# Two of a tile's four expert units evicted by VectorE instead of one

### What does this kernel compute?

```python
x = x + tanh(g_xattn) * xattn(layernorm(x), ctx)
h = layernorm(x)
top_val, top_idx = top_k(softmax(h @ Wg), 2)
top_w = top_val / (sum(top_val) + 1e-09)
x_experts = einsum('btd,edm->btem', h, We)          # all 8 experts
x = x + tanh(g_ffn) * sum(take(x_experts, top_idx) * top_w)
```

### What was edited?

VectorE takes out units 0 and 2 of a tile (in the last tile still all four), ScalarE units 1 and 3 into a buffer of four slices instead of six. GpSimd sums four slices with a 512-wide and a 256-wide addition, where it had five operations a tile with the addition to `xt`, and now does all of it in `finish`, which stands at the place of the next tile's unit 0.

```diff
     def by_dve(t, u):
-        return u == 0 or t == NT - 1
+        return u % 2 == 0 or t == NT - 1
...
-        o_act = [sb(f"o_act{p}", [P, E - 2, D]) for p in range(2)]
+        o_act = [sb(f"o_act{p}", [P, E // 2, D]) for p in range(2)]
...
-                        ins = act.activation(o_act[t % 2][:, 2 * (u - 1) + j, :], ...
+                        ins = act.activation(o_act[t % 2][:, u - 1 + j, :], ...
...
             def slot(s, place):
                 for t, u in units(s, place):
                     link = 4 * t
-                    if u == 3 and t < NT - 1:
-                        pool.wait_ge(s_unit_act, 3 * t + 2)
-                        wait(pool, s_o, t)
-                        pair = o_act[t % 2][:, 0:4, :].rearrange("l (u j) d -> l u j d", j=2)
-                        pool.tensor_tensor(o_pair[:, :, :], pair[:, :, 0, :], pair[:, :, 1, :], ALU.add).then_inc(s_o_pair, 1)
-                        pool.wait_ge(s_o_pair, link + 1)
-                        pool.tensor_tensor(o_pair[:, 0, :], o_pair[:, 0, :], o_pair[:, 1, :], ALU.add).then_inc(s_o_pair, 1)
                     if u == 0 and t > 0:
                         finish(t - 1)
 
             def finish(t):
-                link = 4 * t
-                pool.wait_ge(s_unit_act, 3 * t + 3)
+                link = 2 * t
+                pool.wait_ge(s_unit_act, 2 * t + 2)
+                wait(pool, s_o, t)
+                pair = o_act[t % 2][:, :, :].rearrange("l (u j) d -> l u j d", j=2)
+                pool.tensor_tensor(o_pair[:, :, :], pair[:, :, 0, :], pair[:, :, 1, :], ALU.add).then_inc(s_o_pair, 1)
+                pool.wait_ge(s_o_pair, link + 1)
+                pool.tensor_tensor(o_pair[:, 0, :], o_pair[:, 0, :], o_pair[:, 1, :], ALU.add).then_inc(s_o_pair, 1)
                 pool.wait_ge(s_o_pair, link + 2)
-                pool.tensor_tensor(o_pair[:, 1, :], o_act[t % 2][:, 4, :], o_act[t % 2][:, 5, :], ALU.add).then_inc(s_o_pair, 1)
-                pool.wait_ge(s_o_pair, link + 3)
-                pool.tensor_tensor(o_pair[:, 0, :], o_pair[:, 0, :], o_pair[:, 1, :], ALU.add).then_inc(s_o_pair, 1)
-                pool.wait_ge(s_o_pair, link + 4)
-                pool.wait_ge(s_o_dve, 2 * (t + 1))
+                pool.wait_ge(s_o_dve, 4 * (t + 1))
                 pool.tensor_tensor(xt[t % TR][:, :], xt[t % TR][:, :], o_pair[:, 0, :], ALU.add).then_inc(s_o, 1)
```

More of the change, by code:

```diff
@@ L506, in slot @@
                     for j in range(2):
-                        ins = act.activation(o_act[t % 2][:, 2 * (u - 1) + j, :], bank_m[n % 3][:, j * D:(j + 1) * D], ACT.Copy,
+                        ins = act.activation(o_act[t % 2][:, u - 1 + j, :], bank_m[n % 3][:, j * D:(j + 1) * D], ACT.Copy,
                                              scale=w8[:, t, 2 * u + j:2 * u + j + 1])
```

### What did one profiled run look like?

One profiled execution on the slowest core, in us unless ns is written; L12 is line 12 of the kernel. 1 busy time (PEld: TensorE's weight loads), 2 busy tenths in 40 slices (PEclk: granted clock), 3 DMA queues, 4 the chain that ended last, 5 costly groups with the idle time before them and its releaser, 6 DMA issues.

```text
span 381.0 us, 7475 instructions
## 1 busy us (share of the span) xinstructions
PE 363.5 (95%) x2092; PEld 304.6 (80%) x2092; DVE 297.3 (78%) x1090; ACT 214.0 (56%) x598; POOL 227.1 (60%) x285
## 2 busy tenths in 40 slices
PE   7569799999999999999999999999999999999996
PEld 6457578888888888888888888888888888888884
DVE  2558899999876899887776778996676998776676
ACT  3747556555655666566466556754656557544350
POOL 2345544947574657647565646829645667556584
PEclk9859999999999999999999999999999999999999
DMA  6965623334323324332333332332423222100000
GB/s 190 261 170 172 199 81 106 120 106 115 124 88 109 116 78 127 93 120 95 107 105 91 94 122 83 112 112 79 140 65 114 88 90 75 61 26 28 26 28 28
DMA packets 29016, 39.48 MB, mean 104 GB/s; under 512 B 2832, under 2 KB 24848, under 8 KB 28976
## 3 DMA queue, kind: packets, MB, share of 16 engines
q1 hardware_dynamic: 28688, 38.74, 34.3%
q10 hardware_dynamic: 288, 0.28, 0.2%
HBM read 31.67 MB, written 3.67 MB: 93 GB/s over the span
## 4 chain that ended last, share of the span: by engine, by line
PE 84%; DVE 5%; DMA 3%; issue 3%; ACT 2%; POOL 1%; SPq 1%; DVEq 0%; ACTq 0%; POOLq 0%
PE bank_m L364 40%; PE bank_q L364 10%; PE bank_h L420 10%; PE bank_s L431 9%; PE bank_q L467 6%; DMA wqv<-in_W_qv 3%; PE bank_t L488 3%; PE bank_t L440 2%; PE bank_t L402 2%; PE bank_er L411 1%; DVE xt L617 1%; PE bank_er L445 1%; POOL wexp_lo L809 1%; DVE h L705 1%; DVE hc_junk L744 1%
## 5 line engine op out<-in xcount | busy, mean ns | idle before, releaser
L507 ACT ACTIVATE o_act<-bank_m,w 128x256 f32<-128x256 f32 x162 | 67.9, 470 | 58.3 <-PE bank_m L364 58.0
L364 PE MATMUL bank_m<-wexp_hi,hT_hi 128*128 128x512 f32 x224 | 91.3, 408 | 0.0
L364 PE MATMUL bank_m<-wexp_lo,hT_hi 128*128 128x512 f32 x224 | 88.5, 395 | 0.0
L364 PE MATMUL bank_m<-wexp_hi,hT_lo 128*128 128x512 f32 x224 | 88.5, 395 | 0.0
L809 POOL TENSOR_TENSOR f_lo<-f,f_hi 128x224 fp32r<-128x224 f32 x32 | 21.7, 677 | 56.1 <-ACT f_hi L590 56.1
L431 PE MATMUL bank_s<-cT,qT 128*112 128x375 f32 x128 | 47.4, 493 | 7.6 <-issue 6.0
L364 PEld LDWEIGHTS bank_m<-wexp_lo,hT_hi 128*128 128x128 f32 x224 | 42.1, 188 | 10.2
L420 PE MATMUL bank_h<-aT,c_in 125*128 125x112 f32 x384 | 48.1, 275 | 0.8 <-DMA c_in<-in_ctx 0.8
L364 PEld LDWEIGHTS bank_m<-wexp_hi,hT_hi 128*128 128x128 f32 x224 | 42.2, 188 | 7.5
L364 PEld LDWEIGHTS bank_m<-wexp_hi,hT_lo 128*128 128x128 f32 x224 | 42.3, 189 | 7.3
L420 PEld LDWEIGHTS bank_h<-aT,c_in 125*128 125x128 f32 x384 | 45.4, 192 | 1.0 <-ACT aT L544 1.0
(11 more groups left out here) (93 smaller groups left out, 835.8 us busy)
## 6 DMA issues: line engine op xcount, KB each, us to landing
cT<-in_ctx_t SPq DMA_DIRECT2D x32, 375.0 KB, 3.9
c_in<-in_ctx SPq DMA_DIRECT2D x32, 375.0 KB
x_in<-in_x SPq DMA_DIRECT2D x32, 112.0 KB, 2.3
out_x<-xt SPq DMA_DIRECT2D x28, 128.0 KB, 3.1
wexp<-in_We SPq DMA_DIRECT2D x8, 256.0 KB, 4.5
wqv<-in_W_qv SPq DMA_DIRECT2D x1, 1024.0 KB, 12.9
xt<-x SPq DMA_DIRECT2D x8, 112.0 KB, 2.2
xt<-x SPq DMA_DIRECT2D x8, 96.0 KB, 2.1
```

The source lines that it names most:

```text
L364: mm = pe.matmul(dst, lhs[a], rhs[b], start=first and n == 0, stop=last and n == 2)
L507: ins = act.activation(o_act[t % 2][:, 2 * (u - 1) + j, :], bank_m[n % 3][:, j * D:(j + 1) * D], ACT.Copy, scale=w8[:, t, 2 * u + j:2 * u ...
```

### What were the times without the change?

| | before |
|---|---|
| median of 3 runs | 384.16 us (384.08 to 384.7) |
| profiled execution: its own time | 382.76 us |
| profiled execution: span | 381.0 us |
| PE busy | 363.5 us (95%) |
| VectorE (DVE) busy | 297.3 us (78%) |
| ScalarE (ACT) busy | 214.0 us (56%) |
| GpSimd (POOL) busy | 227.1 us (60%) |
| mean granted TensorE clock | 0.987 of full speed |

### What was expected?

The prediction took TensorE to bound the kernel where the change acts, and added one cost, 7 x 0.19 = 1.3 us for GpSimd's longer finish: 384.16 + 1.3 = 385.5 us, between 383.6 and 388.3 us.

### What happened to the run time?

Slower: a run takes 0.98% more time than it did.

The changed kernel takes 387.64 us (median of 7 runs, 386.47 to 388.71) against 384.08 us for the kernel before (7 runs, 382.66 to 385.52): a ratio of 1.0098, 95% interval 1.0068 to 1.0128. It is slower by 3.56 us.

A forecast was written before the change was run, and what follows sets the result against it.

The forecast's parts named there:

- one term, 1.3 us for a longer finish of GpSimd: Ahead of the transposes: finish grows by about 0.54 us, overrunning its room by 0.19 us some seven times, 1.3 us.
- work taken from ScalarE or GpSimd in the middle cannot shorten the kernel, and only a new wait of TensorE can lengthen it: In the 50 us from 180 us TensorE is busy throughout and bounds the kernel, against 36.99 us of VectorE work.
- VectorE stays below TensorE, though with less room for being late: In the 50 us from 180 us: VectorE had 13 us free, of which about 4 fill up.
- at best, the tail gives back 0.8 us of TensorE's idle time: Last 51 us: lighter GpSimd shortens TensorE's idling by at most about 0.8 us, giving 383.4 us; faster by over 0.2%: 0.16.
- a finish of GpSimd longer by 0.54 us overruns the 0.35 us of room ahead of the transposes by 0.19 us: First unit in a step's third place: the 1,437 ns sum replaces the 895 ns one, delaying the power h needs.
- The other way that was weighed: ScalarE, freed of the third unit, hands over earlier, so finish starts sooner and no wait arises; faster by over 0.2%: 0.16.
- there are seven such places, 1.3 us: u = 0 lies in the third place in two of eight steps, some seven times: 7 x 0.19 = 1.3 us.

### Why was the prediction right in its direction and its range, and too small in size?

**What the loss is.** The changed kernel took 387.64 us against 384.08 us, 3.56 us more, and 2.95 us of it arise in the tail, between the start of the last batch's similarity products and TensorE's last product (52.35 us against 49.40 us). There TensorE waits 1.42 us for the PSUM bank of unit 2 of tile 24 and 1.05 us for the normalized rows h of the last tile; the kernel before has neither wait. With the old split put back in tiles 24 to 26 alone the kernel took 384.26 us and the tail 49.41 us; with the new split in tiles 24 and 25 alone, 386.79 us and 52.34 us. That is the main cause, shown from both sides: two evictions given to VectorE where its order is late. It is not the amount of work given to it: with every tile split the new way and VectorE's order changed in one step, the tail took 49.41 us again.

**What was luck.** The forecast of 385.5 us stood on one term, 1.3 us for a longer finish of GpSimd, and that term measured 0.30 us. The 2.95 us of the tail had no term in the sum. So the direction was right and the time lay inside the range for the larger part by luck.

**The step that work taken from ScalarE or GpSimd in the middle cannot shorten the kernel, and only a new wait of TensorE can lengthen it.** Right. ScalarE lost 22.0 us and GpSimd 43.1 us of busy time, and the kernel got no faster for it. In the profiled executions 3.50 us were lost in the middle and the tail, where TensorE came to wait for VectorE's h and evictions.

**The step that VectorE stays below TensorE, though with less room for being late.** Right as an average (in the 50 us from 180 us its work rose from 36.99 to 40.20 us), and yet the step that failed: it asked how full VectorE is and not where in its order the new evictions stand. The kernel is a pipeline of steps, each with four places for units. In the last step but two, whose places hold two units each, VectorE waits for the routing logits, does the top-2 work and only then takes out units of the second to fourth place. The trace of the kernel before had the price. Its timeline of TensorE and of VectorE:

```profile
360.93 0.40 PE L364 MATMUL bank_m<-wexp_hi,hT_hi 128*128 128x512 f32 x1
...
361.57 0.99 DVE L617 SCALAR_TENSOR_TENSOR xt<-bank_m,w,xt 128x256 f32<-128x256 f32 x2
```

At 360.93 TensorE began unit 1 of tile 25, in the bank that unit 2 of tile 24 had left, taken out by ScalarE. VectorE came to its first eviction behind the top-2 work at 361.57. Had it been that unit, the bank would have come free at 361.57 + 0.99 = 362.56, so 1.63 us late. In the changed kernel, counted from the start of the last similarity products, TensorE starts there 1.58 us later. With only that eviction moved ahead of the wait for the logits, the tail became 1.69 us shorter (50.66 us), and the kernel took 385.42 us.

**The step that, at best, the tail gives back 0.8 us of TensorE's idle time.** Wrong in its sign. The prediction put TensorE's idle time of the last 51 us to the side of gains and did not ask what the last units do to VectorE's order; the tail lost 2.95 us.

**The step that a finish of GpSimd longer by 0.54 us overruns the 0.35 us of room ahead of the transposes by 0.19 us.** The mechanism is right where it was read, and the step took 0.19 us more, but that the two figures agree is luck. GpSimd's power, from which VectorE makes h, came 0.65 us later from the common mark (190.66 against 188.31, less the 1.70 us by which the step began later), and the load of the transposes 0.35 us later (191.71 against 189.66, less 1.70). Their products began only 0.14 us later (191.72 against 189.88, less 1.70), as the load had stood 0.22 us ahead of them before. The other way that was weighed, a finish that starts sooner because ScalarE hands over earlier, did not come: GpSimd's sums start there at the same point from the common mark, 185.82 before and 187.53 after.

**The step that there are seven such places, 1.3 us.** This term was mis-sized. Up to the last steps the order of the tiles has four, of which two overran, by 0.19 us and 0.11 us, so 0.30 us; a fifth lies in the last step but two, and there the power waited for VectorE's statistics and not for the sum. Another early step lost 0.28 us in its wait for h: an extra eviction pair of 1.01 us, and behind it a VectorE instruction that took 1.29 us beside GpSimd's 512-wide sum (0.43 us in the same step before). The middle as a whole, the 22 steps up to the last similarity products, lost 0.55 us, and 0.55 to 0.74 us in every kernel that has the new split there; in the kernel with the old split there and the new one in tiles 24 and 25 it lost nothing (238.67 us). Which part of it each of these causes makes is read from the traces, and no run took it apart.

**GpSimd has a hand in the tail after all.** The statistics of the last tile stood behind an eviction that had been ScalarE's, so h came just after GpSimd's new 512-wide sum had begun, and took 1.35 us beside it. With the first of the two evictions moved ahead and that sum put off, h took 0.41 us, and 0.93 of the 1.20 us by which the late h held TensorE back were gone; the tail became only 0.32 us shorter (50.34 against 50.66 us), as TensorE then waited 0.34 us for a later eviction. With the statistics moved ahead of the second eviction instead, and the first ahead of the logits, the kernel with every tile split the new way took 384.48 us, ratio 1.0029 (1.0000 to 1.0058), its tail 49.41 us. In the first wait, too, a VectorE instruction of the top-2 work took 1.14 us beside that sum, and 0.18 us elsewhere in the same trace. But in the kernel before, two instructions of this work were long as well (0.73 and 0.67 us), and from the logits' maximum to the eviction it took 1.93 us there and 1.83 us after, so the new sum did not lengthen it. Whether the bank wait would shrink with GpSimd's work elsewhere was not tried.

### What carries over to other kernels?

When work moves to an engine with a fixed order, look up each moved instruction's new place in that order, above all in the first and last steps where the schedule is irregular: what does the engine wait for just before it, and who needs its result next. A mean of busy time hides this, since two of 27 tiles made nearly all the loss here. Here the late evictions were cured by order alone: with one of them moved ahead of a wait that it doesn't need, and the last tile's statistics ahead of the other, the tail took as long as before the change.

### What did the runs show of the hardware?

VectorE took over 54 evictions, 25.8 us (29.8 to 55.6 us), but its busy time rose only by 6.5 us, from 297.3 to 303.8 us. Some of its other instructions became shorter: the sums for `hc_junk` from 400 to 311 ns in the mean, the 2-wide `hc` from 355 to 279 ns. That fits a GpSimd with less to do: of the 64 sums for `hc_junk`, 22 began beside a running GpSimd instruction before the change and 9 after it, and those that began beside none took 0.25 to 0.27 us in both traces. An instruction that is held so ends shortly after the GpSimd instruction beside it: h took 1.35 us from 370.00, to 371.35, where GpSimd's sum ran from 369.94 to 371.21, and 0.41 us with no sum beside it; the evictions, which read PSUM, took 0.47 to 0.49 us each, with and without a sum beside them. The Trainium skill, SBUF — State Buffer, section "Who interferes with whom", names a port pair that VectorE and GpSimd share: of a VectorE instruction in a two-port mode and a GpSimd instruction, or of one with two inputs in SBUF and a GpSimd instruction that reads SBUF, the one that is issued later waits until the other is done, and a VectorE instruction with at most one SBUF input outside those modes does not wait. The rows on h and on the evictions agree.
